# Order of TensorE's work in each pass of a mixture-of-experts stage

## What was changed

In each pass TensorE now turns the rows of i+3, makes the outer products of i-3, turns the activation of i-1, and then makes the inner products of i+1. ScalarE and VectorE take the results in that order. Two waits go, because an earlier wait in the new order stands for them: the inner products no longer wait for the activation of i-1, and the turning of the activation no longer waits for the copy of the one two before. The wait of the inner products for their turned rows stays only where the turning of rows i+3 has not already waited for the same thing.

```diff
@@ ScalarE, the loop over the work
                 if i + 3 < len(WORK):
                     copy_rows(i + 3)
+                if 0 <= i - 3 < len(WORK):
+                    take_out(i - 3)
+                if 0 <= i - 1 < len(WORK):
+                    copy_act(i - 1)
                 if 0 <= i + 1 < WHOLE_SILU:
                     tanh(i + 1)
                 elif WHOLE_SILU <= i + 1 < len(WORK):
                     silu(i + 1)
-                if 0 <= i - 1 < len(WORK):
-                    copy_act(i - 1)
-                if 0 <= i - 3 < len(WORK):
-                    take_out(i - 3)
@@ TensorE
+            def turned_behind(i):
+                return i + 2 < len(WORK) and IN_TURN[IN_TURN.index(("tile", i + 2)) - 2] == ("tile", i)
+
             def inner(i):
...
-                if i >= 2:
-                    pe.wait_ge(act_ready, i - 1)
-                pe.wait_ge(xT_copied, i + 1)
+                if not turned_behind(i):
+                    pe.wait_ge(xT_copied, i + 1)
...
             def turn_act(i):
                 pe.wait_ge(act_ready, i + 1)
-                if i >= 2:
-                    pe.wait_ge(actT_copied, i - 1)
@@ TensorE, the loop over the work
                     turn_rows(i + 3)
                 if i == -2:
                     turn_num()
+                if i == 1:
+                    pe.wait_ge(ring_read, slot(STEPS, 0))
+                if 0 <= i - 3 < len(WORK):
+                    outer(i - 3)
+                if 0 <= i - 1 < len(WORK):
+                    turn_act(i - 1)
                 if 0 <= i + 1 < len(WORK):
                     inner(i + 1)
-                if i == 1:
-                    pe.wait_ge(ring_read, slot(STEPS, 0))
-                if 0 <= i - 1 < len(WORK):
-                    turn_act(i - 1)
-                if 0 <= i - 3 < len(WORK):
-                    outer(i - 3)
@@ VectorE, the loop over the work
+                if 0 <= i - 3 < len(WORK) - 1:
+                    add_shared(i - 3)
                 if 0 <= i + 1 < len(WORK):
                     activate(i + 1)
-                if 0 <= i - 3 < len(WORK) - 1:
-                    add_shared(i - 3)
```

## What the kernel has to compute

```python
h1 = jnp.einsum('td,ehd->teh', xf, w1)
h3 = jnp.einsum('td,ehd->teh', xf, w3)
act = jax.nn.silu(h1) * h3
eout = jnp.einsum('teh,edh->ted', act, w2)
moe_out = jnp.einsum('ted,te->td', eout, combine)
shared = jax.nn.silu(xf @ sw1.T) * (xf @ sw3.T) @ sw2.T
return (moe_out + shared).reshape(bsz, seq_len, dim)
```

## Baseline

| what | value |
|---|---|
| time, median of 3 runs | 940.38 us (940.35 to 940.53) |
| profiled execution, its own time | 939.23 us |
| its span | 937.4 us |
| TensorE (PE) busy | 888.4 us, 95% |
| VectorE (DVE) busy | 708.7 us, 76% |
| ScalarE (ACT) busy | 663.1 us, 71% |
| GpSimd (POOL) busy | 310.7 us, 33% |
| PE busy in 820 to 840 us | 19.79 us of 20.00 |
| PE busy in 840 to 860 us | 17.99 us of 20.00 |
| granted clock in both | 1.00 |

### Profiler output for the unedited kernel

The page is one execution under the profiler, slowest core; times in us unless marked ns, Lnnn a source line. Parts: engine busy times, 40 slices in busy tenths (PEclk is TensorE's granted clock), DMA queues, the critical chain, the costliest instruction groups (busy, mean ns, idle before and its releaser), DMA issues.

```text
span 937.4 us, 18997 instructions
## 1 busy us (share of the span) xinstructions
PE 888.4 (95%) x6843; PEld 505.3 (54%) x6843; DVE 708.7 (76%) x1140; ACT 663.1 (71%) x1489; POOL 310.7 (33%) x360
## 2 busy tenths in 40 slices
PE   8999999899999999999999999999989998899995
PEld 5776775444444444444444444444433576677773
DVE  5327888899999998989989989988896271211487
ACT  4435664388888888888888888877879663466663
POOL 1916887520000000200000200023543446555664
PEclk9999999999999999999999999999999998999998
DMA  9208539203433401101100101002345443345795
GB/s 325 85 1 150 117 98 169 86 10 110 128 114 92 138 10 23 31 8 26 30 19 17 27 8 30 26 28 82 105 137 150 133 117 119 124 138 151 252 309 181
DMA packets 69779, 91.53 MB, mean 98 GB/s; under 512 B 15224, under 2 KB 52602, under 8 KB 69656
## 3 DMA queue, kind: packets, MB, share of 16 engines
q1 hardware_dynamic: 62008, 68.52, 26.3%
q0 software_dynamic: 6928, 18.82, 5.4%
q10 hardware_dynamic: 752, 2.98, 2.1%
HBM read 48.80 MB, written 39.40 MB: 94 GB/s over the span
## 4 chain that ended last, share of the span: by engine, by line
PE 78%; DVE 13%; ACT 3%; issue 3%; DMA 1%; another core or an unknown queue 1%; POOL 0%; POOLq 0%; DVEq 0%; SPq 0%; ACTq 0%
PE psum L1481 20%; PE psum L1391 16%; PE psum L1467 10%; PE psum L1665 9%; DVE mpart L1853 7%; PE psum L1683 4%; PE psum L1311 2%; PE psum L1276 2%; PE psum L1627 2%; PE psum L1441 2%; PE psum L1408 2%; PE psum L1503 1%; PE psum L1284 1%; ACT region L1077 1%; PE psum L1673 1%
## 5 line engine op out<-in xcount | busy, mean ns | idle before, releaser
L1212 ACT ACTIVATE region<-psum 128x512 f32<-128x512 f32 (+1 forms) x832 | 448.4, 605 | 85.7 <-PE psum L1467 69.8
L1853 DVE TENSOR_REDUCE mpart<-psum 128x2 f32<-128x1024 f32 x384 | 462.0, 1222 | 28.9 <-PE psum L1391 22.3
L1481 PE MATMUL psum<-region 128*32 128x256 f32 (+1 forms) x3120 | 248.8, 391 | 2.3 <-ACT numT L1108 0.7
L1391 PE MATMUL psum<-kstack,qstack 63*128 63x512 f32 (+1 forms) x1024 | 211.3, 441 | 9.3 <-DVE mpart L1853 7.1
L1391 PEld LDWEIGHTS psum<-kstack,qstack 63*128 63x128 f32 x1024 | 88.1, 184 | 178.4 <-issue 129.9
L1467 PE MATMUL psum<-qstack,kstack 64*128 64x512 f32 (+1 forms) x832 | 175.4, 407 | 1.1 <-ACT region L1212 0.8
L1481 PEld LDWEIGHTS psum<-region 128*32 128x32 f32 (+1 forms) x3120 | 62.3, 108 | 110.9 <-issue 84.8
L1467 PEld LDWEIGHTS psum<-qstack,kstack 64*128 64x128 f32 (+1 forms) x832 | 111.2, 181 | 17.6 <-ACT region L1212 9.3
L958 POOL TENSOR_TENSOR attnT<-num_c,den_c 128x512 f32<-128x512 f32 x7 | 9.0, 1286 | 309.0 <-DMA den_c<-den_d 309.0
L889 POOL DMA_INDIRECT given_d<-y_out,x_in x79 | 78.1, 989 | 61.3 <-ACT y_out L1184 41.9
L2223 DVE SCALAR_TENSOR_TENSOR act_h<-silu_h,psum 128x128 f32<-128x128 f32 x95 | 27.0, 286 | 89.1 <-ACT silu_h L1166 46.7
(11 more groups left out here) (298 smaller groups left out, 1004.3 us busy)
## 6 DMA issues: line engine op xcount, KB each, us to landing
x_in<-sorted_d SPq DMA_DIRECT2D x79, 129.0 KB
sorted_d<-x_in SPq DMA_DIRECT2D x6, 1548.0 KB, 8.1
given<-given_d SPq DMA_DIRECT2D x16, 512.0 KB
qstack<-qparts_d SPq DMA_DIRECT2D x96, 64.0 KB, 2.3
qparts_d<-region SPq DMA_DIRECT2D x8, 512.0 KB, 2.8
kparts_d<-region SPq DMA_DIRECT2D x4, 800.5 KB, 10.3
kstack<-kparts_d SPq DMA_DIRECT2D x6, 400.2 KB, 10.1
kstack<-kparts_d ACTq DMA_DIRECT2D x6, 400.2 KB, 13.1
```

Source lines behind the costliest of these rows:

```text
L1212: act.activation(prob[0:rows_of, s % 3, j, :], ring(n)[0:rows_of], ACT.Exp).then_inc(ring_read, 1)
L1391: mm = pe.matmul(bank(unit_bank(u) + side)[:, at * w:(at + 1) * w], qstack[rows_of, buffer(G), p, t * P:(t + 1) * P], kstack[rows_of, g * ...
L1481: mm = pe.matmul(bank(NUM_BANK)[VW * j:VW * (j + 1), q], vals[0:r, g, kt, j, :], prob[0:r, s % 3, j, q], start=(kt == 0 and half == 0), st ...
L1853: dve.tensor_reduce(mpart[:, G % 2, qt, :, p, n], both, X, ALU.max).then_inc(max_read, 1)
```

## Expected

TensorE was taken to set the expert stage's pace. Four passes take 6.5 + 1.2 + 0.26 = 8.0 us, 1.0 us more; some 15 such reads add 15 us, the end saves 0.9 us: 954 us, range 935 to 962 us.

## On the chip

Run time stayed within half a per cent, up by 0.19%.

| what | before | after |
|---|---|---|
| time, median of 37 runs | 940.50 us | 942.09 us |
| ratio, 95% interval | | 1.0019 (1.0011 to 1.0028) |
| profiled execution, its own time | 939.23 us | 942.52 us |
| its span | 937.4 us | 940.7 us |
| PE busy | 888.4 us | 887.9 us |

The change costs 1.8 us by the ratio (0.0019 x 940.5 us; its interval is 1.0 to 2.6 us). One of the 37 executions of the kernel after took 4457.81 us for no reason that the record shows; it counts as slow and enters no ratio. The other executions of either kernel lie within some 4 us of its median, so a single trace shows only such differences as return in other traces of the same order.

What follows compares the result with a forecast made beforehand.

Steps and rivals of the forecast that it cites:

- Slower: Whole kernel: the change makes it slower, chance 0.71, against 0.20 for faster and 0.09 for within 0.2%.
- Once in four passes TensorE is held up beyond 1.62 us a pass: Expert stage: four passes should take TensorE 6.5 us, but inner products at 841.43 and 848.51 lie 7.08 us apart.
- The late silu shows the read holding back TensorE's signals: Before the inner products at 848.51: others ended at 845.81, their silu began at 847.77; the register read delays TensorE's signals.
- A read takes some 2.8 us: TensorE's register read of four owners, once in four passes: from about 845.0 to 847.75, some 2.8 us (an estimate).
- The new order starts the read 1.63 us later: Read now stands behind turning the newest activation: begins 1.63 us later, 0.80 us after the inner products' end.
- TensorE has 2.38 us of issued work to cover 0.80 us plus the read: Issued turns, outer and inner products keep TensorE busy 2.38 us; the read lasts until 3.6 us, leaving 1.2 us idle.
- Plus 1.0 us in 15 places: Four passes with a read take 1.0 us more; some 15 of 20 reads lie where TensorE limits: plus 15 us.
- The way to the other side: Short read, other cause of late signals; outer products fill the activation wait, saving 0.5 us in 17 groups, 9 us: 932 us.
- The outer products come sooner, minus 0.9 us at the end: End of the kernel: the last outer products come one set of inner products sooner, minus 0.9 us.

## Afterwards

### Why the forecast was wrong

**The main cause of the measured outcome.** The change costs 1.8 us of 940.5 (ratio 1.0019, interval 1.0011 to 1.0028). The stall that was forecast for every fourth pass is missing, since a read of four owners takes 1.1 to 1.2 us and not 2.8 us (median of 20: 1.06 us before, 1.19 us after) and the work already issued just covers it. What loss the traces place lies in the first dozen passes, where the pipeline holds little work. With the new order in passes up to 11 alone the kernel took 1.0013 (1.0001 to 1.0026) of the time before, with it up to pass 23 alone 1.0017 (1.0002 to 1.0032), and with it from pass 24 on alone 1.0005 (0.9991 to 1.0020), which is not to be told from no change; the intervals overlap, so the times by themselves don't place it. The new order is about 1.2 us later by some 781 us: 34.2 to 34.6 us from the third set of inner products to the twentieth in five traces with single reads, against 33.0 to 33.5 us in four with the old order. Two places make it. In front of the first expert's inner products TensorE reads the owners behind the wait for the newest activation; it idles 1.06 us there against 0.35 us, the first outer products (0.43 us) now stand ahead of those inner products too, and that pass takes about 1.1 us more. And TensorE meets the rank product (a matmul that ranks the rows within their experts) at the head of a pass, whose operand VectorE still makes: before, the turned activation and the outer products (0.54 us) stood behind the inner products and filled that wait; after, they are done already. The timeline of the kernel before there:

```profile
766.00 0.27 PE L1548 MATMUL psum<-chosen,before 128*128 128x64 f32 x1 [0.36 <-issue]
```

and of the kernel after:

```profile
767.64 0.27 PE L1548 MATMUL psum<-chosen,before 128*128 128x64 f32 x1 [0.95 <-DVE chosen L2018]
```

The shared tile behind it comes 3.68 to 3.69 us after its predecessor in every trace of the new order and 3.09 to 3.10 us in every one of the old; 0.4 us of the 0.6 us come back three passes later (2.4 us against 2.8 us). The other 0.6 us of the 1.8 us are placed by no trace; they lie within the interval.

**"Slower", 0.71: right by luck.** The forecast put the loss into stalls at the reads of the steady passes, which didn't come; it named neither the first expert tile nor the rank product.

**"Once in four passes TensorE is held up beyond 1.62 us a pass": right.** In 53 passes of the steady stretch four traces of the old order took 90.8 to 93.3 us (mean 92.0), three of the new 91.9 to 92.6 us (mean 92.1). With 12 of the 13 reads in it left out, both took less: 88.35 us (old) and 88.72 us (new). By these traces a read costs about 0.3 us in either order ((92.0 - 88.35) / 12). The times of the whole kernels give less, 1.5 us for 18 reads in the old order and some 2.6 us in the new, so the size is only roughly known. In the new order part of it is not idle time: the first inner products behind a read take some 1.1 us instead of 0.87 us.

**"The late silu shows the read holding back TensorE's signals": wrong, and the mistake all else hung on.** In the kernel before, the read in question ran from 844.05 to 845.24 us, by its own row in the trace, and was over 2.5 us before the late silu began at 847.77. It stood in front of the inner products at 846.41 us, which started without a gap, and not in front of those at 848.51. With every read done twice, into two sets of registers (new order), the silu of the inner products at 850.86 us began 0.04 us after their end, and the next ones were as prompt; with no read near, one began 1.58 us late. Of 54 sets in the steady stretch the silu began more than 0.5 us late in 23 before, in 26 with one read left in the new order, and in 2 with the reads doubled so. The lateness is no measure of a read.

**"A read takes some 2.8 us" (for four owners): the step that failed, by more than double.** It was worked out from the late silu, while the trace of the kernel before has the 20 reads as rows of their own: 0.78 to 1.28 us, median 1.06 us. In the kernel after they took 0.99 to 1.56 us, median 1.19 us, and 40 reads in the kernel with doubled reads 0.94 to 1.49 us. The Trainium skill, "Runtime: NRT & Kernel Launch", section "Instruction fetch mechanics", gives about 200 ns per register for loads of registers from HBM, which for four registers would make 0.8 us (an estimate by that page). These registers are loaded from SBUF, and the runs show somewhat more; the measurement decides.

**"The new order starts the read 1.63 us later": little more than half of that.** With doubled reads it began mostly 0.86 us after the start of the inner products two sets ahead in the old order and 1.71 to 1.80 us after it in the new, about 0.9 us later. The forecast let the old order's read begin as soon as an older activation was there. But in TensorE's list the turning of rows stands just ahead of that read, and it waits until ScalarE has copied the rows turned before: in the kernel with doubled reads the old order's last 14 pairs of reads began 0.05 to 0.31 us after such a copy ended.

**"TensorE has 2.38 us of issued work to cover 0.80 us plus the read": right, and one read nearly fills it.** From the inner products' end to the read's start it was 0.69 us with doubled reads (851.89 to 852.58) and 0.94 us in the kernel after (848.38 to 849.32), and 0.17 us pass between the read's end and the inner products. With a read of 1.2 us that makes 2.1 to 2.3 us of the 2.38 us. So with one read TensorE idled behind five of the last 13 reads, for 0.45 us at most. With two reads it idled 0.7 to 1.3 us at each of the last 13 and the kernel took 954.4 us, while the old order, which starts the reads sooner, took 943.1 us. That 954.4 us meets the 954 us forecast for the change is in part chance: two reads took 2.2 to 2.7 us there and not 2.8 us, and TensorE waited in 17 places and not in 15.

**"Plus 1.0 us in 15 places": the failed term.** Of the forecast idle time of 1.2 us a read, 0.1 us is left on average (1.3 us in 13 reads), and the two orders take the same time for the steady passes (92.0 and 92.1 us). With the new order from pass 24 on alone the ratio to before was 1.0005 (0.9991 to 1.0020), where the forecast had nearly all of its 15 us. The change's own trace shows 1.4 us less than the trace before in that stretch, but two other traces of the old order lie 2.2 and 2.5 us under that one.

**The way to the other side (932 us): half right.** Its premises held: the read is short, and the late silu has another cause. The 9 us it hoped for did not come: the steady passes gained nothing (92.0 and 92.1 us).

**"The outer products come sooner, minus 0.9 us at the end": not seen.** What follows the last inner products does not get shorter, and those inner products stand 0.54 us later in the order, behind one turning of an activation and two outer products. From the last inner products of the stretch to the end of the span it is 15.15 us before (922.25 to 937.4) and 15.21 us after (925.49 to 940.7).

**Left open.** Why ScalarE's silu sometimes begins 1.6 to 2.0 us after the inner products' end on record, and whether the signal is late or the modelled end is early. And the stretch from 781 to 816 us, where the rows of the last chunk are scattered: TensorE stands idle there for 7.9 us of 35 before and 10.4 us after. The time from the third set of inner products to the 32nd spread from 65.0 to 67.9 us over four kernels that begin in the new order with single reads and from 65.3 to 67.8 us over four that begin in the old, while the trace of the change itself took 69.3 us. The stretches around there at the lower granted clock (0.50) add up to 6.8 us before and 10.2 us after, and to 6.8 to 13.6 us in the other kernels, of either order. Single traces don't tell what the order does there. No run moved the first read alone or put the two waits back alone, so what each of them is worth is not shown.

### What to carry to other kernels

In this kernel, moving a slow scalar operation (the read) behind a wait cost nothing that could be measured in the steady passes as long as wait plus operation ended within the work already issued, and the excess once they didn't. Compute that margin (here 2.38 us, of which one read with its wait took 2.1 to 2.3 us) and measure the operation before multiplying its excess by a count. Look first whether the trace has a row for it: sequencer instructions such as a register load count as busy on no engine, but the view of their source line gives their durations. To measure what it costs, double it and make both results used, and look in the built program whether both are there. A rotation of the steps that left the steady state alone was decided here in the first passes, and at every extra piece of work that sits at the head of one: look at what used to fill those waits. The steps that now stand ahead of the last link of the chain to the end add their own time once (here 0.54 us).

### What the runs showed of the hardware that was not expected

- A read of four values from SBUF into TensorE's registers took 0.76 to 1.91 us over all traces (medians 0.99 to 1.20 us), and TensorE's issued work ran on meanwhile without a gap (852.58 to 854.28 us with doubled reads).
- After a standstill the inner products ran at half speed: in the kernel after, those at 794.15 took 2.07 us and the next 1.91 us instead of 1.03 us, with a granted clock of 0.50 from 794.1 to 800 us. TensorE had been idle for 7.5 us of the 9 us ahead of them (2.41 + 4.46 + 0.68 us). This is the lower of its two levels (1.2 and 2.4 GHz), and it occurs with both orders (0.50 from 788 to 791 us before).
- By the profile, whose TensorE ends are modelled, TensorE's results reached ScalarE up to 2.0 us late (845.81 to 847.77 us in the kernel before) without TensorE having idled between, and 1.58 us late with no read near. In the kernel whose TensorE idled 0.7 to 1.3 us every fourth pass the silu came more than 0.5 us late in 2 of 54 sets.
